# A vision block on one core: FFN square sums by ScalarE, GpSimd and one-column matmuls, and a new order of work

## Chip, core and metric

The kernel runs on one core of one Trainium2 chip, as one launch. The metric is the device time of the launch in microseconds (us), with the inputs in DRAM at its start and the whole output in DRAM at its end. "TensorE", "VectorE", "ScalarE", "GpSimd" and "SyncE" are the core's engines; the profile calls them PE, DVE, ACT, POOL and SP. PEld is TensorE's loading of weights.

## What is computed

32 images of 3 x 112 x 112 are cut into patches of 16 x 16 (49 tokens an image), embedded to 256 values a token, and go through an attention-like layer and a feed-forward layer (FFN), each with a layer norm ahead and a residual around. Cut to what matters:

```
h = patches(x) @ tok_W.T + tok_b
a = layernorm(h)                     # mean 0, variance 1 over the 256 values
h = h + a + ln(blended(a)) @ Wo + bo # blended: cumulative sums over the 49 tokens, weighted
                                     # by cos/sin of positions and of keys, gates, gelu, softmax
y = layernorm(h)
u = gelu(rmsnorm(y) @ ternary(w_up).T)     # 1024 values a token
out = h + rmsnorm(u) @ ternary(w_down).T
# rmsnorm(v) = v / (sqrt(mean(v * v)) + 1e-8)
# ternary(w): 1, 0 or -1 by |w| > 0.5 * mean(|w|)
```

The change is about the mean of `u * u` over the 1024 values of each token, and about the order of nearly all work.

## The kernel before

**Groups and tiles.** The tokens are worked on in four groups g = 0 to 3 of eight images (392 tokens); the second half of the kernel regroups them as tiles of 128 tokens, 384 a group and 416 in the last (three tiles, in the last a fourth of 32 rows). For accuracy most matmul operands are split into a 16-bit head and a 16-bit rest ("heads" by ScalarE, "rests" by VectorE), and a product takes two or three matmuls.

**Who does what.** Every engine has its own program, in which a helper is called for each step and group, in an order written out by hand at the program's end: GpSimd at lines 565 to 615, ScalarE 830 to 957, VectorE 1286 to 1443, TensorE 1702 to 1914, SyncE's DMA queue 409 to 469. Engines meet only by counting semaphores; an instruction waits in its queue and everything behind it waits too. PSUM is four pairs of banks, `P01`, `P23`, `P45` and `P67`, and tables such as `UP_AT` say which pair a step of a group uses. A pair is free for its next user once its last reader is done, and TensorE's program has waits for that between the calls.

**The start.** SyncE loads the token weights, the images (`load_x`, line 402), six attention weights (line 417), then the FFN weights `up_f` (line 419) and `dn_f` (line 421), 1 MB each, and then issues six DMA transposes (line 429) that flip the second half of the images for groups 2 and 3; a transpose waits for the pixels to be sorted, and for the embedding of groups 0 and 1 (`embedded`) to have read its target. TensorE embeds (`embed`, line 1487: six calls a group, six matmuls each, done for groups 0 and 1 first), transposes h to tokens on partitions (`h_to_T`), and VectorE takes the statistics (`stats_h`, line 1056); GpSimd takes the power, ScalarE normalises (`normalise_h`, line 662), VectorE adds the residual (`residual`, line 1073). The bias of the output projection is computed on TensorE (`output_bias`, line 1546) and copied by VectorE (line 1088). It is added to the residual by GpSimd for group 0 and by VectorE (`biased_h`, line 1067) for the other three.

**FFN weights.** ScalarE sums their absolute values (`weight_sums`, line 687), TensorE spreads the sum to all partitions (`weight_means`, line 1556), VectorE makes thresholds and ternary weights (`thresholds`, `ternary_below`, `ternary`, lines 1097 to 1115), TensorE transposes them.

**The middle.** For each group, VectorE multiplies and scans (`pos_terms`, `scan_pos`, `scan_kv`, a scan being a running sum over 784 elements a partition, line 1175), GpSimd multiplies and adds (`pos_products`, `pos_sum`, `kv_products`, `kv_sum`), ScalarE takes gelu, tanh and sines, TensorE projects (`project`, line 1560). `blend`, `z_to_F` and `attention_out` (line 1651) end the attention; `second_residual`, `stats_h2`, `normalise_h2` and `x2_to_F` (line 1663) lead into the FFN, which starts for a group when VectorE has done `x2_rests` (line 1244).

**The FFN.** A group's 1024 hidden values are computed in four blocks q. For each: `ffn_up(g, q)` (line 1667, eight matmuls into one PSUM pair), `ffn_gelus` (line 798, ScalarE, in place), `hidden_heads` (line 803, ScalarE, PSUM to SBUF) and `hidden_rests` (line 1248, VectorE), then `ffn_down(g, q)` (line 1690). The squares come by `gram` (line 1679): the hidden values of a tile of 128 tokens are multiplied with themselves, 128 x 128 products of which only the diagonal is wanted; VectorE's `square_sums` (line 1253) multiplies with a scaled identity `gmask` and reduces. Then GpSimd takes the root (`pow_ss`), VectorE the reciprocal (`output_factors`), and `outputs` (line 1274) scales the down result and adds the residual.

**Idle matmuls.** `keep_warm` (line 1450) and `fill_gap` (line 1455) multiply constants into a free bank, in the places where TensorE would wait.

Of the kernel before, what the change touches and what calls it, by code (L numbers as in the profile page):

```python
# [30 lines left out]
def vit_block_program(nc, x, tok_W, tok_b, phases, Wpv, bpv, Wk, bk, Wkv, bkv, Wg1, bg1, Wg2, bg2,  # L31
# [35 lines left out]
    with ExitStack() as ctx:  # L67
# [302 lines left out]
        TOKW_AT = (P23[:, 0, :], P67[:, 0, :], P45[:, 1, :])  # L370
        VEC_AT = P23[:, 0, :]
        TABLE_AT = P45[:, 1, :]
        BIAS_AT = P01
        THR_AT = (P67[:, 1, :], P01[:, 0, :])
        TERN_AT = (P23[:, 0, :], P23[:, 1, :], P23[:, 0, :], P23[:, 1, :])
        X_AT = (P01, P23, P45, P67, P23, P45)
        EMBED_AT = (P67, P01, P01, P67)
        HT_AT = (P23, P45, P45, P01)
        X1_AT = (P23, P45, P67, P23)
        G1_AT = (P23, P67, P23, P45)  # L380
# [1561 lines left out]
```

## Time and profile before

| | us |
|---|---|
| median of three runs | 200.01 |
| lowest and highest | 199.88, 201.25 |
| the profiled execution | 199.59 |
| its span, first to last instruction | 197.80 |

| engine | busy us in the span | share |
|---|---|---|
| TensorE | 187.6 | 95% |
| VectorE | 165.3 | 84% |
| ScalarE | 126.7 | 64% |
| GpSimd | 95.0 | 48% |

The profile is of one execution. Durations of rows are from start to modelled end; of instructions that follow each other on an engine, the end of one overlaps the start of the next, so the distance of two starts says what one costs. This holds most for matmuls, where the chain of waits gives the distances. Numbers such as L1567 are lines of the kernel; one line can serve many calls.

### The profile page before, as it was taken

To read this page: it belongs to the slowest core of one execution; us is meant where nothing else is said; L and a number is where in the kernel's file an instruction comes from. 1 tells how busy PE (TensorE), PEld (TensorE's weight loads), DVE (VectorE), ACT (ScalarE), POOL (GpSimd) and SP (SyncE) were. 2 spreads that over 40 slices of the span, in tenths; PEclk is the share of its full clock that TensorE was granted. 3 is DMA by queue.
4 is the path that set the end of the run, shared out by engine and by line. 5 is a ranking of instruction groups with operands and counts; after the bars stand their busy time and mean duration, and the time that the engine had idled before them with its cause. 6 is when DMAs were issued, how large, how long until landed. Compare 5 with 4: busy or idle time off the path is not lost.

```text
span 197.8 us, 3654 instructions
## 1 busy us (share of the span) xinstructions
PE 187.6 (95%) x1318; PEld 130.3 (66%) x1318; DVE 165.3 (84%) x385; ACT 126.7 (64%) x206; POOL 95.0 (48%) x67
## 2 busy tenths in 40 slices
PE   7799999899998999999999999899999999999991
PEld 2466567566665666665668767579859867875660
DVE  4277989799989999999999999999998879357333
ACT  0585799975486898966889494695177328637200
POOL 4012078174564873995798875990590033010020
PEclk9999999999999999999999999999999999999997
DMA  6999999990000000012221000000002000103002
GB/s 213 293 287 279 283 388 285 219 161 4 3 0 0 0 3 0 0 54 64 81 71 60 3 2 0 0 5 2 0 3 80 0 3 0 53 0 109 0 3 88
DMA packets 17710, 15.33 MB, mean 77 GB/s; under 512 B 10440, under 2 KB 16508, under 8 KB 17692
## 3 DMA queue, kind: packets, MB, share of 16 engines
q1 hardware_dynamic: 17396, 15.03, 28.2%
q8 instruction: 11, 0.18, 0.4%
q10 hardware_dynamic: 296, 0.06, 0.2%
q14 instruction: 7, 0.06, 0.1%
HBM read 9.47 MB, written 1.61 MB: 56 GB/s over the span
## 4 chain that ended last, share of the span: by engine, by line
PE 58%; DVE 18%; DMA 12%; issue 3%; SPq 3%; ACT 2%; POOL 1%; DVEq 0%
PE pair L1567 14%; PE pair L1697 11%; PE pair L1674 7%; DMA dn_f<-in_L_ffn_w_down_dram 6%; PE pair L1496 6%; PE pair L1687 6%; DMA arena<-in_x_dram 6%; DVE arena L1175 4%; DVE st L1050 3%; PE pair L1658 2%; PE pair L1520 2%; PE pair L1526 2%; DVE arena L1126 2%; SPq L417 2%; PE pair L1609 1%
## 5 line engine op out<-in xcount | busy, mean ns | idle before, releaser
L1567 PE MATMUL pair<-x_h,aw_h 128*128 128x392 f16 x88 | 29.3, 333 | 0.1
L1567 PE MATMUL pair<-x_h,aw_l 128*128 128x392 f16 x88 | 29.3, 332 | 0.0
L1567 PE MATMUL pair<-x_l,aw_h 128*128 128x392 f16 x88 | 29.2, 332 | 0.0
L1175 DVE TENSOR_TENSOR_SCAN arena<-inside,arena 128x784 f32<-128x784 f32 x16 | 28.8, 1813 | 0.0
L1496 PE MATMUL pair<-x_h,tokw_hl 128*128 128x392 f16 x96 | 25.2, 329 | 0.0
L1697 PE MATMUL pair<-dnT,arena 128*128 128x256 f16 (+1 forms) x208 | 24.9, 273 | 0.0
L801 ACT ACTIVATE pair<-pair 128x768 f32<-128x768 f32 (+1 forms) x16 | 13.0, 814 | 17.1 <-PE pair L1674 17.1
L1697 PEld LDWEIGHTS pair<-dnT,arena 128*128 128x128 f16 (+1 forms) x208 | 19.7, 98 | 4.0 <-issue 1.5
L1674 PE MATMUL pair<-x_h,upT 128*128 128x384 f16 (+1 forms) x64 | 21.1, 330 | 1.0 <-DVE arena L1165 0.9
L1674 PE MATMUL pair<-x_l,upT 128*128 128x384 f16 (+1 forms) x64 | 21.0, 329 | 0.0
L1250 DVE TENSOR_TENSOR arena<-pair,arena 128x768 f16<-128x768 f32 (+1 forms) x16 | 15.3, 968 | 4.5 <-ACT arena L808 4.4
L526 POOL TENSOR_TENSOR arena<-arena,table 128x784 f32<-128x784 f32 x8 | 14.9, 1864 | 6.9 <-DVE arena L1175 6.9
L1496 PE MATMUL pair<-x_l,tokw_hl 128*128 128x392 f16 x48 | 15.8, 329 | 0.0
L563 POOL TENSOR_TENSOR sr<-ss,p_half 128x3 f32<-128x3 f32 (+1 forms) x4 | 3.6, 890 | 22.6 <-DVE ss L1261 22.6
L555 POOL TENSOR_TENSOR zrs<-zve,p_minus_half 128x3 f32<-128x3 f32 (+1 forms) x4 | 4.2, 1043 | 20.4 <-DVE zve L1213 20.4
L1496 PEld LDWEIGHTS pair<-x_h,tokw_hl 128*128 128x128 f16 x96 | 9.5, 98 | 6.0
L808 ACT ACTIVATE arena<-pair 128x768 f16<-128x768 f32 (+1 forms) x16 | 13.0, 822 | 0.4
L1567 PEld LDWEIGHTS pair<-x_h,aw_l 128*128 128x128 f16 x88 | 8.6, 98 | 6.3
L1567 PEld LDWEIGHTS pair<-x_h,aw_h 128*128 128x128 f16 x88 | 8.6, 98 | 5.7 <-DVE x_h L1217 0.2
L1687 PE MATMUL pair<-arena 128*128 128x256 f16 (+1 forms) x104 | 12.3, 267 | 0.0
L1567 PEld LDWEIGHTS pair<-x_l,aw_h 128*128 128x128 f16 x88 | 8.6, 98 | 5.6 <-issue 0.2
L1687 PEld LDWEIGHTS pair<-arena 128*128 128x128 f16 (+1 forms) x104 | 9.3, 98 | 2.4 <-issue 1.1
(209 smaller groups left out, 463.9 us busy)
## 6 DMA issues: line engine op xcount, KB each, us to landing
arena<-in_x_dram SPq DMA_DIRECT2D x6, 784.0 KB, 7.7
up_f<-in_L_ffn_w_up_dram SPq DMA_DIRECT2D x1, 1024.0 KB, 10.3
dn_f<-in_L_ffn_w_down_dram SPq DMA_DIRECT2D x1, 1024.0 KB, 12.5
out_dram<-aw_f SPq DMA_DIRECT2D x4, 256.0 KB, 2.1
tokw_f<-in_L_tok_W_dram SPq DMA_DIRECT2D x1, 768.0 KB, 4.5
aw_f<-in_L_attn_Wg_dram SPq DMA_DIRECT2D x1, 512.0 KB, 8.0
out_dram<-aw_f SPq DMA_DIRECT2D x4, 128.0 KB, 2.7
aw_f<-in_L_attn_Wpv_dram SPq DMA_DIRECT2D x1, 256.0 KB, 7.6
```

The source lines that it names most:

```text
L526: nc.gpsimd.tensor_tensor(halves(m), halves(m), tab, ALU.mult).then_inc(pos_multiplied, 1)
L555: nc.gpsimd.tensor_tensor(zrs[:, g, 0:NTW[g]], zve[:, g, 0:NTW[g]], p_minus_half[:, 0:NTW[g]], ALU.pow).then_inc(zrs_done, 1)
L801: nc.scalar.activation(u, u, ACT.Gelu).then_inc(gelu_done, 1)
L808: nc.scalar.activation(ghl[:, 2 * q:2 * q + 2, 0, 0:TW[g]], UP_AT[g][q][:, :, 0:TW[g]], ACT.Copy).then_inc(g_head, 1)
L1050: ins = nc.vector.bn_stats(st[0:rows(t), t, :], src[0:rows(t), t * D:(t + 1) * D])
L1175: nc.vector.tensor_tensor_scan(m, inside[:, :], u, 0.0, ALU.mult, ALU.add).then_inc(done, 1)
L1250: nc.vector.tensor_tensor(ghl[:, 2 * q:2 * q + 2, 1, 0:TW[g]], UP_AT[g][q][:, :, 0:TW[g]], ghl[:, 2 * q:2 * q + 2, 0, 0:TW[g]], ALU.subtra ...
L1496: ins = mm(EMBED_AT[g][:, m, 0:TG].rearrange("p (w r) -> p w r", w=SIDE), w[:, j * D + m * 128:j * D + (m + 1) * 128], v[:, j, :].rearrang ...
L1567: ins = mm(images(o), w[:, at:at + 128], v, start=(n == 0), stop=(n == total - 1))
L1674: ins = mm(UP_AT[g][q][:, f % 2, 0:TW[g]], upT[:, k, f * 128:(f + 1) * 128], v[:, k, :], start=(i == 0), stop=(i == 2 * DH - 1))
L1687: ins = mm(o, v[:, 0, :], v, start=(f == 0 and t % 2 == 0), stop=(f == FC - 1 and t in (1, 2)))
L1697: ins = mm(wide(DOWN_AT[g])[0:n, t, :], ghl[:, f, a, t * 128:t * 128 + n], dnT[:, f, :], start=(f == 0 and a == 0 and t % 2 == 0), stop=(f ...
```

## The change

1. **Square sums.** `gram`, `gmask` and the diagonal reduction go. ScalarE squares each block out of PSUM (`hidden_squares`), GpSimd adds the four blocks (`square_adds`, three adds a group), TensorE multiplies the two halves of the sum with a column of 1/1024 (`square_totals`, one column for each tile and half), VectorE copies the result. The square sums lie in `up_t` and `dn_t`, the ternary weights' buffers, free by then.
2. **Idle matmuls.** `fill_gap` and its five calls (19 matmuls of 128 columns) go; `keep_warm` has 26 matmuls as before, in other places.
3. **DMA queue.** The six transposes are issued ahead of the two FFN weight loads.
4. **Order and banks.** The hand-written order of all engines and the tables of PSUM pairs are new. On ScalarE the weight sums stand behind the normalisation and the heads of groups 0 and 1, on VectorE the thresholds behind the residuals. The bias is added as before, by GpSimd for group 0, by VectorE for the other three.

The diff, cut:

```diff
-        hF = [sb(f"hF{i}", [128, DH, TG]) for i in range(2)]
+        hF_all = [sb(f"hF{i}", [128, DH, TW[-1]]) for i in range(2)]
+        sq_sum = [a[:, :].bitcast(F32)[:, 0:DH * TW[-1]].rearrange("p (h t) -> p h t", h=DH) for a in (up_t, dn_t)]
+        mean_col = sb("mean_col", [128, 1])
-        DOWN_AT = (P01, P67, P45, P23)
+        DOWN_AT = (P23, P45, P01, P23)
+        GRAM_AT = (P01[:, 0, :], P67[:, 0, :], P45[:, 0, :], P01[:, 0, :])
-        UP_AT = ((P45, P01, P67, P23), (P45, P67, P23, P45), (P23, P45, P01, P23), (P01, P23, P67, P45))
+        UP_AT = ((P45, P01, P45, P67), (P45, P67, P01, P23), (P01, P23, P67, P23), (P23, P45, P67, P01))
...
+            def square_adds(g, q):
+                pool.wait_ge(squared, NQ * g + q + 1)
+                if q > 1:
+                    pool.wait_ge(sq_added, 3 * g + q - 1)
+                s = sq_sum[g % 2][:, :, 0:TW[g]]
+                nc.gpsimd.tensor_tensor(s, s, (kvg, hF_all[0], kvg)[q - 1][:, :, 0:TW[g]], ALU.add).then_inc(sq_added, 1)
...
+            def hidden_squares(g, q):
+                act.wait_ge(gelu_done, NQ * g + q + 1)
+                if q == 0 and g > 1:
+                    act.wait_ge(totals_in_psum, g - 1)
+                elif q == 0:
+                    act.wait_ge(ternT_in_psum, 4)
+                elif q == 3:
+                    act.wait_ge(sq_added, 3 * g + 1)
+                elif g > 0:
+                    act.wait_ge(sq_added, 3 * g - (q - 1))
+                o = (sq_sum[g % 2], kvg, hF_all[0], kvg)[q]
+                nc.scalar.activation(o[:, :, 0:TW[g]], UP_AT[g][q][:, :, 0:TW[g]], ACT.Square).then_inc(squared, 1)
...
             def square_sums(g):
-                dve.wait_ge(gram_read, NQ * (g + 1))
...
+                dve.wait_ge(totals_in_psum, g + 1)
+                n = min(NTW[g], NW)
+                ins = nc.vector.tensor_copy(ss[:, g, 0:n], GRAM_AT[g][:, 0:n])
...
-            def gram(g, chunks):
...
+            def square_totals(g):
+                pe.wait_ge(sq_added, 3 * (g + 1))
+                for t in ((0, 1, 2) if NTW[g] == NW else (0, 1, 3, 2)):
+                    for k in range(DH):
+                        ins = mm(GRAM_AT[g][0:rows(t), t:t + 1], sq_sum[g % 2][:, k, t * 128:t * 128 + rows(t)], mean_col[:, :],
+                                 start=(t == 0 and k == 0), stop=(t == NW - 1 and k == DH - 1))
+                ins.then_inc(totals_in_psum, 1)
...
-            def fill_gap(at, n):
-                pe.wait_ge(dve_step, 1)
-                for _ in range(n):
-                    mm(at[:, 0:128], ones[:, :], ones[:, :], start=True, stop=True)
```

How the order moves, at three places. First SyncE's DMA queue, from the last attention weight (`Wo`) to the last transpose; `up_f` and `dn_f` are the FFN weights, `x_h` and `x_l` the targets of the transposes. Before:

```order
L417 DMA aw_f<-in_L_attn_Wo_dram 128x2x256
L419 DMA up_f<-in_L_ffn_w_up_dram 128x8x256
L421 DMA dn_f<-in_L_ffn_w_down_dram 128x2x1024
L429 DMA_TRANSPOSE x_h<-arena 128x14x112
L429 DMA_TRANSPOSE x_l<-arena 128x14x112
```

In the changed kernel:

```order
L420 DMA aw_f<-in_L_attn_Wo_dram 128x2x256
L428 DMA_TRANSPOSE x_h<-arena 128x14x112
L428 DMA_TRANSPOSE x_l<-arena 128x14x112
...
L430 DMA up_f<-in_L_ffn_w_up_dram 128x8x256
L432 DMA dn_f<-in_L_ffn_w_down_dram 128x2x1024
```

The two loads have moved behind all six transposes, and with them behind everything that a transpose waits for.

Second, VectorE's queue from group 0's offsets (`nmr`) to the start of the middle, `pos_terms(0)` (`arena<-pair,vec_s,table`). `thr` are the thresholds, `tokw_f<-up_f,thr` is `ternary_below(0)`, `res` the residual, `x_l<-pair,x_h` is `x1_rests`, `hF` is `h_bias`. Before:

```order
L1065 TENSOR_REDUCE nmr<-nr 98x4
L1099 TENSOR_REDUCE thr_sum<-pair 128x1
L1100 TENSOR_SCALAR thr<-thr_sum 128x1
L1101 TENSOR_SCALAR thr<-thr_sum 128x1
L1109 TENSOR_SCALAR tokw_f<-up_f,thr 128x2048
L1075 TENSOR_TENSOR res<-pair,ring_T 98x1024
L1070 TENSOR_TENSOR pair<-pair,bias_T 98x1024
L1114 SCALAR_TENSOR_TENSOR up_t<-up_f,thr,tokw_f 128x2048
L1079 TENSOR_TENSOR x_l<-pair,x_h 128x16x49
L1075 TENSOR_TENSOR res<-pair,ring_T 98x1024
```

In the changed kernel:

```order
L1124 TENSOR_TENSOR res<-pair,ring_T 98x1024
L1119 TENSOR_TENSOR pair<-pair,bias_T 98x1024
L1124 TENSOR_TENSOR res<-pair,ring_T 98x1024
L1128 TENSOR_TENSOR x_l<-pair,x_h 128x16x49
L1085 TENSOR_SCALAR hF<-pair,vec 128x7x56
L1148 TENSOR_REDUCE thr_sum<-pair 128x1
L1149 TENSOR_SCALAR thr<-thr_sum 128x1
L1150 TENSOR_SCALAR thr<-thr_sum 128x1
L1158 TENSOR_SCALAR tokw_f<-up_f,thr 128x2048
L1128 TENSOR_TENSOR x_l<-pair,x_h 128x16x49
L1163 SCALAR_TENSOR_TENSOR up_t<-up_f,thr,tokw_f 128x2048
```

The thresholds and the ternary weights now stand behind both residuals, group 0's `x1_rests` and group 2's `h_bias`.

Third, ScalarE's queue at the end, group 3's four FFN blocks (`pair<-pair` is gelu, `arena<-pair` the head; in the changed kernel the writes to `dn_t`, `kvg` and `hF` are the squares). Before, behind group 3's `x2_heads`, in turns four times over:

```order
L796 ACTIVATE x_h<-pair 128x832
L801 ACTIVATE pair<-pair 128x2x416
L808 ACTIVATE arena<-pair 128x2x416
L801 ACTIVATE pair<-pair 128x2x416
L808 ACTIVATE arena<-pair 128x2x416
```

In the changed kernel:

```order
L821 ACTIVATE pair<-pair 128x2x416
L834 ACTIVATE dn_t<-pair 128x832
L821 ACTIVATE pair<-pair 128x2x416
L840 ACTIVATE arena<-pair 128x2x416
L834 ACTIVATE kvg<-pair 128x832
L821 ACTIVATE pair<-pair 128x2x416
L840 ACTIVATE arena<-pair 128x2x416
L834 ACTIVATE hF<-pair 128x832
L821 ACTIVATE pair<-pair 128x2x416
L840 ACTIVATE arena<-pair 128x2x416
L834 ACTIVATE kvg<-pair 128x832
L840 ACTIVATE arena<-pair 128x2x416
```

Each block has three operations in place of two, and the next block's gelu goes ahead of this block's head.

## Rows read from the trace of the kernel before

**Rows 1.** The page, 40 equal slices: tenths busy, granted clock, DMA share.

```profile
PE   7799999899998999999999999899999999999991
...
DVE  4277989799989999999999999999998879357333
...
PEclk9999999999999999999999999999999999999997
DMA  6999999990000000012221000000002000103002
```

**Rows 2.** Stretch: length; busy us of PE, PEld, DVE, ACT, POOL; clock; DMA share; GB/s.

```profile
60.00:128.00 68.00, 66.89 (x439) 44.82 (x436) 66.86 (x132) 52.17 (x87) 50.98 (x27) 1.00 0.08 25
```

**Rows 3.** The chain of waits: start us, us, what.

```profile
83.55 0.83 PE pair L1618 x6
...
160.67 4.01 PE pair L1674 x24
...
172.38 2.73 PE pair L1687 x24
...
182.04 0.82 PE pair L1687 x8
...
184.81 2.88 PE pair L1687 x24
187.69 5.88 PE pair L1697 x48
```

**Rows 4.** The chain of waits where group 1's FFN starts.

```profile
140.68 0.84 issue
```

**Rows 5.** Timeline of the start, TensorE, ScalarE, VectorE: start us, us, what, idle before.

```profile
31.22 1.03 PE L1550 MATMUL pair<-aw_f,lnbb 128*98 128x256 f32 x4
...
33.75 0.28 PE L1558 MATMUL pair<-abs_sum,ones 128*128 128x4 f32 x2
...
36.22 0.35 PE L1558 MATMUL pair<-abs_sum,ones 128*128 128x4 f32 x2 [0.75 <-ACT dn_t L692]
...
35.98 3.73 ACT L668 ACTIVATE ring_T<-pair,nmr,nr 98x256 f32<-98x256 f32 x8
...
30.17 1.42 DVE L1042 BATCH_NORM_STATS2 st<-pair 98x6 f32<-98x256 f32 x4
...
35.30 0.15 DVE L1065 TENSOR_REDUCE nmr<-nr 98x4 f32<-98x8 f32 x1
...
36.94 1.28 DVE L1109 TENSOR_SCALAR tokw_f<-up_f,thr 128x2048 f16<-128x2048 f32 x1
38.13 1.22 DVE L1075 TENSOR_TENSOR res<-pair,ring_T 98x1024 f32<-98x1024 f32 x1
...
49.45 2.22 DVE L1126 SCALAR_TENSOR_TENSOR arena<-pair,vec_s,table 128x392 f32<-128x392 f32 x4
```

**Rows 6.** Groups of instructions: count, then busy us, mean ns, idle before.

```profile
L808 ACT ACTIVATE arena<-pair 128x768 f16<-128x768 f32 x12 | 9.6, 808 | 0.3
...
L532 POOL TENSOR_TENSOR arena<-arena 128x784 f32<-128x784 f32 x4 | 7.5, 1863 | 0.4 <-ACT arena L813 0.3
...
L1261 DVE CUSTOM_DVE_ANT_0 junk<-pair,gmask 128x256 f32<-128x256 f32 x12 | 5.1, 424 | 3.4 <-PE pair L1687 3.2
...
L1079 DVE TENSOR_TENSOR x_l<-pair,x_h 128x784 f16<-128x784 f32 x4 | 3.8, 959 | 0.0
```

**Rows 7.** Timeline of SyncE's DMA queue (SPq): start us, us to issue.

```profile
21.03 4.52 SPq L421 DMA_DIRECT2D dn_f<-in_L_ffn_w_down_dram  x1
25.68 4.77 SPq L429 DMA_TRANSPOSE x_h<-arena  x1
...
35.70 2.00 SPq L429 DMA_TRANSPOSE x_l<-arena  x1
```

**Rows 8.** DMA issues: count, KB each, median us from issue to landing.

```profile
up_f<-in_L_ffn_w_up_dram SPq DMA_DIRECT2D x1, 1024.0 KB, 10.3
```

**Rows 9.** Timeline of GpSimd, a key product beside a scan.

```profile
95.01 3.11 POOL L538 TENSOR_TENSOR arena<-arena,key_s 128x784 f32<-128x784 f32 x1 [3.41 <-DVE arena L1175]
```

More of the change, by code:

```diff
@@ L369, in vit_block_program @@
         BIASED_BY_POOL = (0,)
[L370 to L380, printed above, removed]
@@ L899, in _ @@
+            gelu_g1(2, 0)
+            gelu_g1(2, 1)
+            kv_carry(1)
+            z_heads(0)
+            denominator_squares(0)
+            gates(2)
+            key_sines(2)
+            gelu_bh(2)
+            tanh_key(3)
+            pos_carry(2)
+            key_magnitudes(3)
             denominator_squares(1)
-            tanh_key(3)
-            key_magnitudes(3)
             key_sines(3)
+            gelu_g1(3, 0)
+            kv_carry(2)
+            gelu_g1(3, 1)
             z_heads(1)
@@ L904, in _ @@
             token_carry(3)
-            gelu_g1(3, 0)
-            gelu_g1(3, 1)
-            scale_pos(2)
-            denominator_squares(2)
-            gelu_bh(3)
-            normalise_h2(0)
-            pos_carry(3)
-            gates(3)
-            x2_heads(0)
+            gates(3)
+            normalise_h2(0)
+            gelu_bh(3)
+            x2_heads(0)
+            pos_carry(3)
+            scale_pos(2)
             ffn_gelus(0, 0)
-            kv_carry(2)
+            hidden_squares(0, 0)
@@ L916, in _ @@
             hidden_heads(0, 0)
             ffn_gelus(0, 1)
+            hidden_squares(0, 1)
             hidden_heads(0, 1)
             ffn_gelus(0, 2)
+            hidden_squares(0, 2)
             hidden_heads(0, 2)
+            z_heads(2)
             ffn_gelus(0, 3)
+            hidden_squares(0, 3)
             hidden_heads(0, 3)
+            kv_carry(3)
             normalise_h2(1)
+            denominator_squares(2)
+            x2_heads(1)
             scale_pos(3)
-            kv_carry(3)
@@ L926, in _ @@
-            z_heads(2)
-            x2_heads(1)
             ffn_gelus(1, 0)
+            hidden_squares(1, 0)
             hidden_heads(1, 0)
             ffn_gelus(1, 1)
+            denominator_squares(3)
+            hidden_squares(1, 1)
+            ffn_gelus(1, 2)
             hidden_heads(1, 1)
-            ffn_gelus(1, 2)
+            hidden_squares(1, 2)
+            hidden_heads(1, 2)
             ffn_gelus(1, 3)
-            hidden_heads(1, 2)
-            hidden_heads(1, 3)
             normalise_h2(2)
@@ L1302, in _ @@
             h_bias(1)
-            table_copy()
+            output_bias()
             stats_h(0)
             stats_h(1)
-            output_bias()
             h_offsets(0)
-            thresholds(0)
             h_offsets(1)
-            thresholds(1)
-            ternary_below(0)
             residual(0)
             biased_h(1)
+            residual(1)
+            x1_rests(0)
+            h_bias(2)
+            thresholds(0)
+            ternary_below(0)
+            x1_rests(1)
             ternary(0)
-            x1_rests(0)
-            residual(1)
+            thresholds(1)
+            h_bias(3)
             ternary_below(1)
@@ L1864, in _ @@
+            pos_to_T(3)
             x2_to_F(1)
```

564 lines of the change are left out of this document (276 added, 288 removed).

## The prediction

> **What bounds the kernel now.** I read four views. The 40 slices [rows 1] say that TensorE is busy nearly throughout and at its upper clock level (10 tenths, 2.4 GHz), that VectorE is at 9 from slice 11 to slice 30, and that in the last ten slices VectorE falls to 3 while TensorE stays at 9. So there are two regimes. A stretch of the first [rows 2] puts a number to it: from 60 to 128 us VectorE is busy 66.9 of 68 us. "Busy" of TensorE is no measure of its load, because the ends of matmuls are modelled and overlap; the chain of waits tells its true pace [rows 3]: 24 up matmuls in 4.01 us, 24 Gram matmuls in 2.73, 48 down matmuls in 5.88, and from 160.67 to 193.57 us nothing but TensorE rows, each starting where the last ended. Hence: to about 141.5 us, when VectorE's `x2_rests(1)` is done and lets group 1's FFN begin (140.68 + 0.84 [rows 4]), the queue of VectorE sets the time; after it, TensorE does. The start is a third piece: TensorE asks for the second weight mean at 36.22 us, after ScalarE's absolute sums of the down weights, and these waited for their load, which left SyncE's queue late [rows 5, 7].
>
> **Gram matmuls out, squares in.** Of the four Gram blocks, block 0 stands before 141.5 us, where TensorE isn't the bound: worth nothing. Blocks 1 and 2 are 2.73 us each and block 3 is 0.82 + 2.88 = 3.70 [rows 3]; together 9.2 us leave TensorE's tail. What comes in there are four `square_totals` of 6 to 8 matmuls with one column. The nearest row is token logits, 6 such matmuls in 0.83 us [rows 3]; I take 0.65 each on average, 2.6 us (bounds: nothing, where they fall into a wait, and 1.1 for eight at that pace). VectorE loses 12 reductions of 0.42 us and reads 4 short copies instead [rows 6]: some 5 us, but all of it after 141.5 us, where VectorE has slack, so it is worth nothing. ScalarE gets 16 squares. No square of this size is in the trace; the same tile goes through a plain copy in 0.81 us [rows 6] and effectively 0.78 back to back; bounds 0.7 to 1.0, and 1.3 more each if squares needed a table of their own, against which stands that the small squares of `denominator_squares` run before already among the same functions. That is 12.6 us more for ScalarE. GpSimd gets 12 adds of 768 or 832 elements; adds of 784 take 1.86 us [rows 6], so 1.85 and 2.0.
>
> Does this stay off the path? Per FFN group ScalarE then has 12 x 0.78 for gelu, square, head plus about 3.2 for `normalise_h2`, `z_heads` and `x2_heads`: 12.6 us, against TensorE's up 5.3 + down 5.2 + output projection 2.7 + transposes 1.5 + totals 0.65 = 15.4. So groups 1 and 2 stay TensorE's. In group 3 a second chain runs beside TensorE: after the first up block, ScalarE has eleven operations to the last square (11 x 0.85 = 9.4), then an add of 2.0, the totals 0.8 and the last down block 1.96 (a third of 5.88), 14.2 us. TensorE alone needs 4.2 (three up blocks) + 1.3 + 7.8 (four down blocks) + 0.8 = 14.1. The two are even, so any delay on ScalarE or GpSimd shows there at once. From the new `out_done` and `g_rest` waits, one or two in a group, I put the new waits at 1.4 in all (bounds 0 and 3). On the other side the 0.84 us that TensorE waited from 140.68 on before `ffn_up(1, 0)` [rows 4] goes. The tail: -9.2 + 2.6 - 0.8 + 1.4 = **-6.0 us**. The 4.2 us from the last matmul's end (193.57) to the span's end stay.
>
> **Idle matmuls out.** 19 of 128 columns in five places, all of them before 128 us, where VectorE or a load is the bound: nothing gained (below, what a gap without them may cost). The three-group bias is already as the title says (`BIASED_BY_POOL` is `(0,)` in both): nothing.
>
> **Transposes ahead of the FFN weights.** Before, the down load sat 4.52 us in the issuing queue and the first transpose went out at 25.68 [rows 7]. Now the first waits only for `embedded[0]`, which the new order reaches after `embed(0, 1)`, at about 22.9. Six transposes of 2.0 us each (as the one at 35.70 [rows 7]) with the wait for `embed(0, 5)` at 29.2 before the fifth give 34.9; the up weights are issued at 34.9 and the down weights at 35.7, 14.7 us later than before. Landing: up took 10.3 us from issue with the transposes and the rest beside it [rows 8]. The bytes to move are the same as before, and the DMA engines were done with them at slice 9, about 44 us [rows 1]; so I take 42.5 for up and 44.5 for down, with 39 (if it starts at once) and 46 (10.3 and a bit) as bounds for up.
>
> **The head, step by step.** The last `embed` of groups 0 and 1 ends at 29.2. Then, one behind the other: output bias on TensorE 2.5 (31.22 to 33.75), its copy and both `stats_h` on VectorE 5.1 (30.17 to 35.30), `normalise_h(0)` 1.85 (half of 3.73) [rows 5]: 29.2 + 2.5 + 5.1 + 1.85 = 38.7 for `residual(0)`. Before it ran at 38.13, but with both thresholds (0.35 each) and `ternary_below(0)` (1.2, from 36.94 on) already done; the order now has them later. So VectorE is 0.6 + 1.9 = 2.5 us behind. The order rows show what follows to `pos_terms(0)`: the 11.3 us from 38.13 to 49.45 less 0.4 of waiting, plus what has come in: two `h_bias` and one `x1_rests` (0.9 each [rows 6]), both thresholds and the first `below`, together 15.5 us of work; with stalls of 0.7 (for `normalise_h(1)`) and 0.5 (for the sums of the late weights) that gives 55.4, where before it was 49.45 [rows 5] and would have been 52.1 with the same work done. The head **costs 3.2 us** (2.5 at the residual, 3.3 here, where all of it is in) on the queue that bounds. Some of it returns: before had 1.1 us of idle from 60 to 128 [rows 2] and some before 60 that the new order mostly fills (key, position and residual work of two groups now stand in pairs ahead of what waits). I give it 1.1 back: `x2_rests(1)` ends at 143.6 in place of 141.5, **+2.1 us**.
>
> **Sum.** +2.1 - 6.0 = -3.9 on a profiled execution of 199.59 us (span 197.80 and 1.79 around it): 195.7. The median of the runs shown, 200.01, is 0.4 above that execution, and I forecast a median: 196.1, **196.0 us** in round numbers.
>
> **Adds beside scans.** A key product on GpSimd, of the same size as the adds that take 1.86 us, took 3.11 us at 95.01, while VectorE scanned [rows 6, 9]; I take 1.85 for the new ones, since most of the twelve stand behind the last scan. The Trainium skill, GPSIMD Engine Reference, Key points, says that GpSimd shares its SBUF interfaces with VectorE and that the two contend when VectorE has two SBUF inputs. By that rule every add under a scan is stretched; the long row agrees with it.
>
> **Rivals.**
> 1. The head costs nothing net. VectorE's order only defers work (thresholds, `below`) that fills later idle time, and `x2_rests(1)` stays at 141.5. For: VectorE has over 1 us of idle and loses some more to slow scans. Against: 66.9 of 68 us leaves little to fill. Time: 196.0 - 2.1 = 193.9, less the 1.4 of new waits if they aren't met either: 192.5. I say 193.2, between the two.
> 2. The weights land late. Up lands 10.3 us after issue [rows 8], at 45.2 or 46: `weight_sums(0)` (2.5) ends 48.6 and `thresholds(0)`, in VectorE's queue at 45.2, holds everything behind it for 3.4 us: 199.4. For: the row itself; against: the 2 MB no longer stand beside the transposes but behind them.
> 3. Adds against scans. `square_adds(0, 1..3)` stand among group 3's products; each up to 1.3 us longer (3.11 - 1.86) [rows 9], and two of them delay `pos_sum(3)`, behind whose transposes `x2_to_F(1)` stands on TensorE: +2.6, 198.6. Against: only the group's last scans are left by then. The rule of the GPSIMD page above is this rival's.
> 4. Slower: the transposes block the queue. The first took 4.77 us to issue, with the FFN weights queued right before it [rows 7]. If all six go near that (say 4.2), the up weights go out at 48 and land at 52; the sums end at 54.6 instead of 45.2 and VectorE stands for up to 8.6 us at the thresholds, 204.6. It turns slower than before once up lands 4 us later than I have it, at 46.5, and by over 1% past 48.5. Against it: a later one took 2.00, with the down load's own 4.52 out of the way.
> 5. The clock. With no idle matmuls TensorE may drop to 1.2 GHz in a gap; at half the clock the 24 matmuls that took 4.01 us [rows 3] cost 4 more behind such a gap: 200.0. Against: before, TensorE idled 0.75 us at 36.22 [rows 5] with the clock staying up [rows 1], and my longest new gap is 1.2. The Trainium skill, TensorE: Matmul & The Clock Gate, Part 1, says that throttled is the default and activity releases it; the rows at full clock fit that so far.
>
> **How the numbers follow.** Forecast 0.43 (its own range 194.5 to 198), rival 1 0.22, rival 2 0.13, rival 3 0.08, rival 4 0.09, rival 5 0.05. 1% of 200.01 is 2 us, about what a measurement of this kernel can tell from no change. Faster (below 198.0): nearly all of the forecast and rival 1, 0.65. Same (to 202): rivals 2, 3, 5 and the forecast's edge, 0.22. Slower: rival 4 and the ends of 2 and 5, 0.13. The range takes in rivals 1 to 3 and 5: 191 to 200.5.
>
> **What would show it.** Right: up weights landing at 42 to 43, `residual(0)` near 38.7, `pos_terms(0)` near 55.4, `x2_rests(1)` ending near 143.6, then 50 us to the end with TensorE waiting under 2 us in the middle and almost none in the last group before `square_totals(3)`; the clock at 10 tenths all along. Wrong: VectorE waiting for the weight mean over 2 us; squares much over 0.85; ScalarE idle under 1 us a group in the tail, which would mean that it, not TensorE, paces it; GpSimd's adds over 2.5 us.

## The result and the profile after

The change made the kernel slower: 203.29 us median (201.31 to 205.18, 14 runs) against 199.83 (198.83 to 201.25, 14 runs), ratio 1.0167 with a 95% interval of 1.0137 to 1.0198. I had forecast 196.0 us and a range of 191.0 to 200.5. The medians keep every execution, while a ratio leaves out those over 1.5% above the fastest of their kernel; where the spread itself is the subject I give all three.

The page of after, 40 slices of 5.04 us; it answers to [rows 1]:

```profile
PE   7998999988699799978999998669898999999991
...
DVE  4379978587999897999999999999969698553523
...
PEclk9999999999999969996999999999999999999999
```

VectorE is still full in the middle and slack at the end. What [rows 1] does not have are two dips of the granted clock, in slices 15 and 19, and thin slices of TensorE at 11, 14 and 18. Stretches around the dips (length; busy us of PE, PEld, DVE, ACT, POOL; clock; DMA share; GB/s):

```profile
68.00:70.00 2.00, 0.89 (x10) 0.45 (x8) 2.00 (x4) 1.70 (x4) 0.66 (x1) 1.00 0.15 40
...
71.50:74.00 2.50, 2.50 (x9) 1.16 (x9) 2.50 (x3) 2.50 (x5) 1.96 (x1) 0.50 0.00 0
...
88.00:90.00 2.00, 1.30 (x9) 0.54 (x7) 2.00 (x4) 0.00 (x0) 1.92 (x2) 1.00 0.25 74
90.00:92.00 2.00, 1.49 (x11) 1.21 (x12) 1.74 (x7) 0.00 (x0) 1.96 (x2) 0.87 0.00 0
92.00:94.00 2.00, 2.00 (x8) 0.90 (x7) 2.00 (x5) 0.25 (x1) 1.40 (x1) 0.50 0.00 0
```

Each time TensorE stood for part of the time (busy 0.89 of 2.00 us, then 1.30 and 1.49), then worked without a break at 0.50, that is 1.2 GHz. The timeline shows who waited for it: VectorE, the engine that bounds this stretch.

```profile
68.94 0.62 PE L1671 MATMUL pair<-ident,dn_t 128*128 128x128 f16 x8 [0.68 <-ACT x_l L751]
70.33 0.84 PE L1655 MATMUL pair<-wdiff,x_l 128*128 128x1 f32 x6 [0.77 <-DVE x_l L1221]
71.10 0.47 PE L1658 MATMUL pair<-ident,x_l 1*128 1x1 f32 x3
71.51 0.51 PE L1604 MATMUL pair<-x_h,aw_h 128*128 128x392 f16 x1
...
80.22 2.23 DVE L1175 SCALAR_TENSOR_TENSOR arena<-pair,vec_s,table 128x392 f32<-128x392 f32 x4 [1.47 <-PE pair L1604]
...
105.83 2.66 DVE L1221 TENSOR_TENSOR_SCAN x_l<-inside,x_l 128x392 f32<-128x392 f32 x1
...
111.67 2.47 DVE L1224 TENSOR_TENSOR_SCAN arena<-inside,arena 128x784 f32<-128x784 f32 x1
...
147.04 0.95 DVE L1295 TENSOR_TENSOR x_l<-pair,x_h 128x768 f16<-128x768 f32 x1
```

The line L1604 at 71.51 is the same projection that took 0.33 us before the dip; the matmuls of `gate_hidden(1, 0)` and what follows come late, and `pos_terms(1)` stands 1.47 us. Then two scans take 2.66 and 2.47 us where their equals take 0.96 and 1.78. `x2_rests(1)` ends at 147.91 us (147.04 and 0.87 to the next start), 6.4 later than in before [rows 4]. The head, as in [rows 5] and [rows 7]:

```profile
22.99 3.82 SPq L428 DMA_TRANSPOSE x_h<-arena  x1
...
35.09 2.23 SPq L428 DMA_TRANSPOSE x_l<-arena  x1
37.37 1.08 SPq L430 DMA_DIRECT2D up_f<-in_L_ffn_w_up_dram  x1
...
43.55 0.63 ACT L712 ACTIVATE up_t<-up_f 128x512 f16<-128x512 f32 x1 [1.62 <-DMA up_f<-in_L_ffn_w_up_dram]
...
38.90 1.23 DVE L1124 TENSOR_TENSOR res<-pair,ring_T 98x1024 f32<-98x1024 f32 x1 [0.78 <-ACT ring_T L688]
...
46.65 0.16 DVE L1148 TENSOR_REDUCE thr_sum<-pair 128x1 f32<-128x4 f32 x1 [1.62 <-PE pair L1595]
```

`residual(0)` starts at 38.90 (predicted 38.7) and `pos_terms(0)` at 56.09 (55.4). The end is the chain of waits, against [rows 3]:

```profile
187.94 5.87 PE pair L1731 x48
193.81 1.54 PE pair L1720 x16
195.35 1.99 PE pair L1731 x16
```

From 147.91 to the span's end at 201.6 are 53.7 us, where before had 56.3: the tail gained 2.6 us, not 6.0.

### The profile page after: what moved, and what is told of

It is laid out like the page before. It is cut to its first block, busy times and chain, and to the rows that moved or that the text cites. A ratio compares the mean times of both kernels' runs of the same rounds, so it can differ in the third digit from the quotient of the medians.

```text
span 201.6 us, 3507 instructions
## 1 busy us (share of the span) xinstructions
PE 182.6 (91%) x1228; PEld 122.4 (61%) x1228; DVE 162.6 (81%) x365; ACT 138.9 (69%) x223; POOL 118.5 (59%) x77
## 4 chain that ended last, share of the span: by engine, by line
PE 42%; DVE 19%; DMA 9%; SPq 8%; issue 7%; ACT 7%; POOL 6%; DVEq 0%; POOLq 0%
PE pair L1604 12%; PE pair L1731 9%; PE pair L1711 8%; SPq L428 7%; DMA arena<-in_x_dram 6%; DVE arena L1224 4%; DMA up_f<-in_L_ffn_w_up_dram 3%; PE pair L1720 3%; PE pair L1533 3%; DVE arena L1175 2%; DVE up_f L1248 2%; DVE st L1099 2%; DVE pair L1200 2%; DVE arena L1214 2%; PE pair L1563 2%
## 5 line engine op out<-in xcount | busy, mean ns | idle before, releaser
L1604 PE MATMUL pair<-x_h,aw_h 128*128 128x392 f16 x88 | 30.6, 348 | 1.2 <-ACT x_l L751 0.6
L1604 PE MATMUL pair<-x_l,aw_h 128*128 128x392 f16 x88 | 30.5, 346 | 0.0
L1604 PE MATMUL pair<-x_h,aw_l 128*128 128x392 f16 x88 | 30.4, 346 | 0.0
L527 POOL TENSOR_TENSOR arena<-arena,table 128x784 f32<-128x784 f32 x8 | 17.1, 2146 | 22.6 <-DVE arena L1224 22.6
L1731 PE MATMUL pair<-dnT,arena 128*128 128x256 f16 (+1 forms) x208 | 25.5, 273 | 0.5 <-DVE arena L1299 0.4
L539 POOL TENSOR_TENSOR arena<-arena,key_c 128x784 f32<-128x784 f32 x4 | 9.6, 2408 | 7.1 <-DVE arena L1224 7.1
L1604 PEld LDWEIGHTS pair<-x_h,aw_h 128*128 128x128 f16 x88 | 8.9, 101 | 8.0 <-issue 1.1
L1604 PEld LDWEIGHTS pair<-x_h,aw_l 128*128 128x128 f16 x88 | 9.0, 102 | 7.0 <-issue 1.3
L1604 PEld LDWEIGHTS pair<-x_l,aw_h 128*128 128x128 f16 x88 | 8.9, 101 | 6.7 <-issue 1.8
L751 ACT ACTIVATE x_l<-pair,vec 128x392 f32<-128x392 f32 x8 | 4.6, 586 | 11.2 <-PE pair L1604 11.2
L1711 PEld LDWEIGHTS pair<-x_h,upT 128*128 128x128 f16 x64 | 6.3, 99 | 9.4 <-DVE arena L1299 2.3
L567 POOL TENSOR_TENSOR dn_t<-dn_t,kvg 128x768 f32<-128x768 f32 (+1 forms) x4 | 7.5, 1879 | 7.4 <-ACT kvg L834 7.4
```

The source lines that it names most:

```text
L527: nc.gpsimd.tensor_tensor(halves(m), halves(m), tab, ALU.mult).then_inc(pos_multiplied, 1)
L539: nc.gpsimd.tensor_tensor(halves(m), halves(m), key[g % 2][:, :, :, 1:PADL], ALU.mult).then_inc(kv_multiplied, 1)
L567: nc.gpsimd.tensor_tensor(s, s, (kvg, hF_all[0], kvg)[q - 1][:, :, 0:TW[g]], ALU.add).then_inc(sq_added, 1)
L1604: ins = mm(images(o), w[:, at:at + 128], v, start=(n == 0), stop=(n == total - 1))
L1711: ins = mm(UP_AT[g][q][:, f % 2, 0:TW[g]], upT[:, k, f * 128:(f + 1) * 128], v[:, k, :], start=(i == 0), stop=(i == 2 * DH - 1))
L1731: ins = mm(wide(DOWN_AT[g])[0:n, t, :], ghl[:, f, a, t * 128:t * 128 + n], dnT[:, f, :], start=(f == 0 and a == 0 and t % 2 == 0), stop=(f ...
```

## The experiments

Twelve kernels, each timed against before on the same chip. They ran on four chips, on which the median of before lay between 199.48 and 200.09 us. Those that add lines shift the line numbers a little.

**1. Idle matmuls back into the changed kernel.**

```diff
+            fill_gap(P01[:, 0, :], 4)
             token_logits(0)
...
+            pe.wait_ge(x1_rest, 3)
+            fill_gap(P45[:, 0, :], 4)
             pe.wait_ge(pos_scaled, 1)
...
+            pe.wait_ge(blend_done, 1)
+            fill_gap(P67[:, 0, :], 3)
             token_logits(1)
+            fill_gap(P67[:, 1, :], 3)
```

> The changed kernel with idle matmuls of 128 columns put back into gaps for which a free PSUM bank exists: 4 ahead of token_logits(0), 4 ahead of the wait for pos_scaled, 3 ahead of and 3 behind token_logits(1). Theory A (gaps let TensorE fall to 1.2 GHz at 71.5 and 91.5 us, and part of it reaches VectorE's queue): granted clock 1.00 in 71.5 to 74 and 92 to 94, the 1.47 us wait of pos_terms(1) down to under 0.3, time 1.5 to 2 us less: about 201.5, and a smaller spread. Rival B (the dips lie under VectorE's queue): clock back, time within 0.5 us of 203.2. Rival C: the idle matmuls hold up what is waited for, 0.5 to 1 us more.

Measured: 201.08 us median (200.23 to 204.47), ratio 1.0077 (1.0039 to 1.0115): 2.2 us less than the changed kernel. The stretches of the profiled execution:

```profile
48.00:50.00 2.00, 2.00 (x8) 0.98 (x7) 2.00 (x3) 2.00 (x8) 0.00 (x0) 0.52 0.00 0
50.00:52.00 2.00, 2.00 (x10) 0.91 (x8) 2.00 (x1) 1.98 (x4) 0.00 (x0) 0.63 0.00 0
...
70.00:74.00 4.00, 3.86 (x30) 2.92 (x29) 4.00 (x4) 4.00 (x8) 1.30 (x2) 1.00 0.04 15
...
92.00:94.00 2.00, 2.00 (x15) 1.27 (x14) 2.00 (x4) 0.58 (x1) 1.81 (x1) 1.00 0.00 0
```

`pos_terms(1)`, which stood 1.47 us in the changed kernel, starts without a wait:

```profile
79.54 2.23 DVE L1175 SCALAR_TENSOR_TENSOR arena<-pair,vec_s,table 128x392 f32<-128x392 f32 x4
```

Where idle matmuls were put, the clock holds; in this execution it fell instead at 48 us, behind the 1.92 us in which TensorE waited for the first weight sums. Theory A holds for the gain but not for the spread, which stayed at 4.2 us (3.9 in the changed kernel). The open gap is only part of the reason: the slowest execution, 204.47 us, did have a lower mean clock (0.980), but three others took 202.05 to 203.08 us at 0.999 to 1.000. What the trace of before does without its idle matmuls is the next run.

**2. Before without its idle matmuls** (the five `fill_gap` calls out).

> The kernel before without its 19 idle matmuls (38 rows), nothing else. Theory A: a dip to 1.2 GHz somewhere between 69 and 75 us or at 118 to 130, where the idle matmuls stood, and 1 to 2 us more, 201 to 202. Rival B: no dip or one that VectorE's queue hides, within 0.3 us of 199.8. If B holds here and A holds for the changed kernel, then it is the new order of TensorE's queue that made the gaps long enough, not the missing matmuls by themselves.

Measured: 201.79 us median (198.85 to 204.92) against 200.09 (198.93 to 201.15); ratio 1.0028 (0.999 to 1.0066). The best execution is as good as before's best, the median is 1.7 us worse and the spread is almost three times as wide. The clock fell neither at 69 nor at 118 but here, behind a wait for the second weight mean, where before has six idle matmuls:

```profile
37.38 0.36 PE L1558 MATMUL pair<-abs_sum,ones 128*128 128x4 f32 x2 [2.09 <-ACT dn_t L692]
```

and the stretch after it:

```profile
38.00:40.00 2.00, 2.00 (x7) 0.88 (x6) 2.00 (x4) 2.00 (x6) 0.00 (x0) 0.50 1.04 197
```

So neither A nor B as I had put it (the median is in A's range, the dip is elsewhere and not in every execution): the idle matmuls do not make the kernel faster, they keep slow executions from happening.

**3. Before with the transposes first** (SyncE's order only).

> The kernel before with only SyncE's order changed: six transposes ahead of the two FFN weight loads. Theory D (the late weights cost the head 1.6 us in the changed kernel, and more in an order made for early ones): up lands at 43 to 44 us in place of 31, the first weight mean moves from 33.8 to about 46, and since thresholds and ternary_below(0) stand ahead of residual(0) in VectorE's queue here, 6 to 10 us are lost: 206 to 210. Rival E (VectorE finds other work): under 2 us lost, under 202.

Measured: 213.58 us (212.18 to 214.61), ratio 1.0668 (1.0629 to 1.0708). Theory D, and more than its price:

```profile
42.46 0.63 ACT L692 ACTIVATE up_t<-up_f 128x512 f16<-128x512 f32 x1 [12.11 <-DMA up_f<-in_L_ffn_w_up_dram]
...
45.70 0.16 DVE L1099 TENSOR_REDUCE thr_sum<-pair 128x1 f32<-128x4 f32 x1 [11.03 <-PE pair L1558]
```

ScalarE's weight sums stand ahead of `normalise_h(0)` in this order, so 12.11 us of waiting for the load go straight into VectorE's queue.

**4. The changed kernel with the weights first again** (SyncE's order undone).

> The changed kernel with SyncE's order undone: FFN weights first, transposes behind them. Theory D: the wait of 1.6 us for the weight mean at 46.65 goes and nothing takes its place: 201.6. Rival F (the transposes then come late for the positions of the second half of the embedding, which this order asks for earlier): the first transposes land some 3 us later, embed(2, 0) waits, and the time is 203 or more.

Measured: 207.96 us (205.63 to 209.35), ratio 1.035 (1.0301 to 1.0399), 4.7 us worse than the changed kernel. Rival F, in a stronger form:

```profile
35.98 0.50 PE L1533 MATMUL pair<-x_h,tokw_hl 128*128 128x392 f16 x1 [4.10 <-DMA x_l<-arena]
```

The new order puts `embed(2, 0)`, which needs the transposed pixels, between `h_to_T(0)` and `h_to_T(1)`, so group 1's part of the head waits behind it, and `residual(0)` starts at 43.90 instead of 38.90. The DMA order and the order of the engines are one decision: either alone costs 5 to 14 us.

**5. The squares path alone, in the order of before.** Everything of the path goes in (buffers, `hidden_squares` right behind each `ffn_gelus`, the adds of group 0 behind `pow_gc(3)`, those of the others ahead of `pow_z(3)`, `pow_ss(2)` and `pow_ss(3)`), totals about where the Gram blocks stood. Two other calls move a little: `ffn_down(1, 3)` ahead of group 2's later up blocks, `second_residual(3)` ahead of `square_sums(1)`.

```diff
             ffn_gelus(0, 0)
+            hidden_squares(0, 0)
             hidden_heads(0, 0)
...
-            gram(0, range(NQ))
+            square_totals(0)
```

> The kernel before with the squares path alone: Gram matmuls and their reductions out, 16 squares on ScalarE, 12 adds on GpSimd, four totals; the order of everything else, SyncE's queue and the idle matmuls stay. Theory G (the squares path by itself is worth the 9.2 us of Gram less 5.4 for totals of two rows a call, and about 1 for new waits): 3 us less than before, 197. Rival H (the path by itself loses: ScalarE and GpSimd in series hold the tail): 200 to 202. Rival I (as I first sized it, totals at 2.6): 194.

Measured: 212.12 us (210.14 to 214.06), ratio 1.0623 (1.0558 to 1.0687). All three theories fell; H had the sign, not the size. One wait that shows is at a shared buffer: the fourth square waits for the first add, and the fourth head stands behind it.

```profile
134.85 0.81 ACT L834 ACTIVATE kvg<-pair 128x768 f32<-128x768 f32 x1 [2.15 <-POOL up_t L567]
135.56 0.81 ACT L840 ACTIVATE arena<-pair 128x768 f16<-128x768 f32 x1
```

The stretch around it:

```profile
128.00:148.00 20.00, 16.44 (x112) 13.84 (x113) 13.67 (x28) 10.77 (x19) 13.89 (x10) 0.83 0.01 2
```

TensorE then has gaps of 0.76 and 2.05 us and the clock falls to 0.83 over 20 us; group 1's up block starts at 148.05 instead of 141.5. The tail from there is 60.2 us, 3.9 more than before's, and the clock falls once more in it, at 183 us, behind a wait of 2.01 us. How the 12 us divide between the buffer, ScalarE's longer queue, the places of the totals and the clock was not tried. In this place in the old order the path does not pay; whether another place in it would, no run shows.

**6. Totals in f16**, the last of three adds written as f16.

```diff
-        mean_col = sb("mean_col", [128, 1])
+        mean_col = sb("mean_col", [128, 1], F16)
+        sq16 = [hF_all[1][:, i, :].bitcast(F16).rearrange("p (h t) -> p h t", h=DH) for i in range(2)]
...
-                nc.gpsimd.tensor_tensor(s, s, (kvg, hF_all[0], kvg)[q - 1][:, :, 0:TW[g]], ALU.add)
+                nc.gpsimd.tensor_tensor(s if q < 3 else sq16[g % 2][:, :, 0:TW[g]], s, (kvg, hF_all[0], kvg)[q - 1][:, :, 0:TW[g]], ALU.add)
```

> The changed kernel with the last of the three adds written as f16, so that the totals are single-pass matmuls with a short weight load. Theory J (an f32 call costs two rows and 0.19 us of load each; f16 is one row at 0.098): each square_totals falls from 1.23 to 1.54 us to 0.6 to 0.8, and 2.0 to 2.6 us leave the tail: 200.9. Rival K (the totals stand in waits, so TensorE waits elsewhere instead): totals shorter, time within 0.7 us of 203.2.

Measured: 200.47 us (197.14 to 203.46), ratio 0.9946 (0.9911 to 0.9981): 2.8 us less than the changed kernel, though the median is still above that of before on this chip, 199.73. The groups of the totals in the two kernels (count, then busy us, mean ns, idle), first the changed kernel's, one of its two buffers:

```profile
L1720 PEld LDWEIGHTS pair<-mean_col,up_t 128*128 128x128 f32 x24 | 2.8, 191 | 0.3 <-issue 0.3
L1720 PE MATMUL pair<-mean_col,up_t 128*128 128x1 f32 x24 | 2.9, 247 | 0.0
```

and this run's, both buffers:

```profile
L1721 PE MATMUL pair<-mean_col,hF 128*128 128x1 f16 (+1 forms) x26 | 1.4, 165 | 0.0
L1721 PEld LDWEIGHTS pair<-mean_col,hF 128*128 128x128 f16 (+1 forms) x26 | 1.3, 96 | 0.5 <-issue 0.3
```

Those 24 rows are 12 calls: an f32 matmul is two rows, each with its own load of 0.19 us; an f16 one is a single row with a load of 0.096. Four totals of 1.42, 1.23, 1.26 and 1.54 us (5.45) become 0.29 us of matmul rows each (0.51 for the last). `x2_rests(1)` to the end is 51.4 us here, against 53.7: 2.3 us by this alone. Theory J. This profiled execution had no dip of the clock (1.000), although TensorE has the same gaps of 0.68 and 0.77 us around 70 us as in the changed kernel.

**7. The same in the order of before** (run 5 with f16 totals).

> The kernel before with the squares path alone and f16 totals. Theory G plus J: 3 + 2.3 us less than before, 194.5, the version that beats both. Rival K: no more than 0.7 us below the same with f32 totals.

Measured: 208.69 us (206.58 to 209.93), ratio 1.0411 (1.0359 to 1.0463). J's part is there (3.4 us below run 5), G's is not.

**8. Without the adds.** All twelve and the waits for them are out, so the totals are those of the first block's squares alone.

```diff
-            square_adds(0, 1)
...
-                pe.wait_ge(sq_added, 3 * (g + 1))
+                pe.wait_ge(squared, NQ * (g + 1))
```

> The changed kernel without its 12 adds on GpSimd: each group's totals are taken of the first chunk's squares alone (a quarter of the hidden sum of squares is computed, three quarters are left out). Theory L (adds under VectorE's scans and rests contend for the SBUF and hold GpSimd's queue: the three add rows at 2.9 to 3.3 us, pow_z(2) late at 148.66): the scans beside them fall back to 1.8 us a pair's half, x2_rests(1) ends 0.5 to 1.5 us sooner and the tail loses its 1.59 us wait for zrs: 1.5 to 2.5 us less, 201 to 201.7. Rival M (the adds are off the path altogether): within 0.5 us of 203.2. The long rows at 105.83 and 111.67 us, which stand beside products and not adds, must stay under both.

Measured: 200.88 us (199.29 to 202.52), ratio 1.0052 (1.0022 to 1.0082), 2.4 us less than the changed kernel. That reads like L, but most of it is the clock. At a mean clock of 0.990 or 0.991 seven executions took 200.04 to 201.68 us, where four of the changed kernel at 0.989 to 0.991 took 201.31 to 201.56; at 0.982 and 0.983 two took 202.33 and 202.52, where six at 0.981 to 0.983 took 202.63 to 204.29. In the profiled executions the tail is 53.3 us in place of 53.7. So the adds cost 0.3 us in the tail and, by these few executions, 0.3 to 1 us in all at equal clock. A wait in the tail of the changed kernel, of `second_residual(2)` for `pow_z(2)`, is gone in this run, and with it went no more than these 0.3 us. In the changed kernel it reads:

```profile
149.65 1.27 DVE L1274 SCALAR_TENSOR_TENSOR tokw_f<-pair,zrs,tokw_f 128x256 f32<-128x256 f32 x3 [1.59 <-POOL zrs L556]
```

A slow scan is still there without the adds:

```profile
109.25 3.13 DVE L1208 TENSOR_TENSOR_SCAN arena<-inside,arena 128x784 f32<-128x784 f32 x1
```

The scan of 1.97 us at 143.44 in the changed kernel takes 1.78 here. Why the clock held more often here was not found.

**9. f16 totals and idle matmuls in every long gap:** run 6 and run 1, with 5 idle matmuls ahead of `weight_means(0)` and 3 ahead of `ternary_to_F(0, 0)`.

> The changed kernel with f16 totals, the idle matmuls of the earlier run, and two more sets: 5 ahead of weight_means(0) (the wait at 44 to 46 us, behind which the clock of that earlier run fell instead) and 3 ahead of ternary_to_F(0, 0). Theory A: with every long gap filled the clock stays at 1.00 in nearly all runs, the spread of 6 us shrinks to about 2, and the two gains add: 200.5 - 2.2 = 198.3, below before. Rival N (the clock still falls somewhere, in another gap): spread stays at 4 to 6 us, median 199.5 to 200.5.

Measured: 198.19 us (197.41 to 199.86), ratio 0.9937 (0.9911 to 0.9964). Theory A to 0.1 us: against run 6 the median falls by 2.3 and the spread from 6.3 to 2.45 us.

**10. The up load alone ahead of the transposes.**

```diff
+            sp.dma_start(up_f[:, :].rearrange("p (f d) -> p f d", f=FC),
+                         w_up.rearrange("(f p) d -> p f d", p=128)).then_inc(up_loaded, 16)
             for c in range(C):
```

> The changed kernel with the up weights' load alone back ahead of the transposes, the down weights' behind them. Theory D (the late up load costs the head 1.6 us; the down load's long stay in the queue, 3.7 to 4.5 us, is what delayed the transposes): up lands near 31, the 1.62 us wait of VectorE for the weight mean goes, the first transpose is issued at most 1 us later, and the time is 1 to 1.6 us less, 201.6 to 202.2. Rival O (1 MB ahead of the transposes delays the pixels that embed(0, 4) waits for, as with both loads ahead, where TensorE waited 4.1 us): 204 to 206.

Measured: 203.05 us (199.19 to 204.93), ratio 1.0044 (0.9997 to 1.009). No clear gain; neither theory's numbers came. Two executions, at a mean clock of 0.994, took 199.19 and 199.31 us, less than any of the changed kernel, whose clock was 0.991 at best; the profile is of the first.

```profile
19.84 1.24 SPq L422 DMA_DIRECT2D up_f<-in_L_ffn_w_up_dram  x1
22.27 6.64 SPq L430 DMA_TRANSPOSE x_h<-arena  x1
```

With 1 MB queued ahead the first transpose took 6.64 us to issue instead of 3.82 (6.26 in run 11, which has the same queue). `residual(0)` came at 39.81 instead of 38.90, and ScalarE reached its sums only at 43.01, where it had waited until 43.55 before. The waits change places.

**11. All three together.**

> All three together: f16 totals, idle matmuls, up load first. Theories A and D: 198.3 - 1.3 = 197.0, the fastest of all. Rival O: 200 or more.

Measured: 199.14 us (198.36 to 201.19), ratio 0.9982 (0.9952 to 1.0011): with the clock held, the early up load costs 0.9 us against run 9. The transposes belong first in this order.

**12. Fewer idle matmuls.**

```diff
-            fill_gap(P45[:, 0, :], 4)
+            fill_gap(P45[:, 0, :], 2)
             pe.wait_ge(pos_scaled, 1)
...
-            pe.wait_ge(blend_done, 1)
-            fill_gap(P67[:, 0, :], 3)
             token_logits(1)
```

> The fastest kernel so far (f16 totals and all idle matmuls) with fewer of them: 2 in place of 4 ahead of the wait for pos_scaled, none ahead of token_logits(1). Theory P (those idle matmuls, 0.66 us just ahead of token_logits(1), held it up: VectorE waited 1.38 us for its logits where it waits 0.26 in the changed kernel): that wait falls to under 0.4 and the time to 197.3, if the clock still holds at 1.00. Rival Q (with the gap open again the clock falls behind it in some of the executions): the fastest runs are near 196.5, but the spread grows from 2.5 to over 4 us and the median is 198 to 199.

Measured: 197.41 us (196.59 to 198.49, 6 runs), ratio 0.9878 (0.9833 to 0.9922). Theory P; this one beats both kernels. Six executions are few, but all lie below 198.5 us, with a mean clock of 0.996 to 1.000. The same wait in run 9 and, below it, here:

```profile
89.63 0.22 DVE L1187 TENSOR_SCALAR powers<-pair,small 128x3 f32<-128x3 f32 x1 [1.38 <-PE pair L1664]
```

```profile
90.39 0.22 DVE L1187 TENSOR_SCALAR powers<-pair,small 128x3 f32<-128x3 f32 x1 [0.27 <-PE pair L1664]
```

Its granted clock (the figure behind the five busy times) is at 1.00 over all the stretch of the gaps:

```profile
44.00:94.00 50.00, 46.49 (x326) 31.97 (x325) 46.77 (x80) 37.41 (x65) 26.11 (x14) 1.00 0.13 41
```

## Why the prediction was wrong, step by step

The 3.8 us between the two profiled spans (201.6 and 197.8) against the steps of the sum:

| step | predicted | measured |
|---|---|---|
| head, at `pos_terms(0)` | +3.2 | +4.0 |
| returned by `x2_rests(1)` | -1.1 | -1.4 |
| clock, and what came late behind it | 0 | +3.8 |
| tail | -6.0 | -2.6 |
| sum | -3.9 | +3.8 |

**Head: right, 0.7 short.** 56.09 against 52.1 for before with the same work done. The wait for the late weights was 1.62 us where I had 0.5; the up load landed at 43.55, not 42.5. The miss is no larger than what executions differ by: with the same head, runs 6 and 8 reach `pos_terms(0)` at 57.02 and 55.91.

**Return: right once the clock is taken out.** Run 12, whose clock held, needs 88.0 us from `pos_terms(0)` (56.84) to the end of `x2_rests(1)` (144.82). Before needed 92.07, less 2.65 for the two `h_bias` and the one `x1_rests` that it still does in that time and the changed kernel has behind it, so 89.4.

**Clock: the step that failed.** "Idle matmuls out: nothing gained" priced them as work under a full VectorE and put their purpose into rival 5 at a chance of 0.05. The changed kernel needs 91.8 us over the same stretch as run 12's 88.0. Run 12 has idle matmuls and f16 totals, but neither is needed for this: the profiled executions of run 6, without idle matmuls, and of run 10, without either and with only the up load moved, kept their clock too and both need 87.9. Where the 3.8 us lie can be read from the rows of the changed kernel: `pos_terms(1)` stood 1.47 us for TensorE, which worked at 0.50, and the two slow scans took 1.70 and 0.69 us more than their equals, together 3.86.

The slow scans come from a race with GpSimd. The same two instructions in the changed kernel and, below, in run 6:

```profile
105.82 1.84 POOL L546 TENSOR_TENSOR x_h<-arena 128x784 f32<-128x784 f32 x1
105.83 2.66 DVE L1221 TENSOR_TENSOR_SCAN x_l<-inside,x_l 128x392 f32<-128x392 f32 x1
```

```profile
105.13 0.96 DVE L1222 TENSOR_TENSOR_SCAN x_l<-inside,x_l 128x392 f32<-128x392 f32 x1
105.23 2.51 POOL L547 TENSOR_TENSOR x_h<-arena 128x784 f32<-128x784 f32 x1
```

The one that starts first takes its usual time; the other ends a little less than its own time after the end of the first (0.83 us for the scan in the changed kernel, 1.65 for the sum in run 6). Run 8's scan of 3.13 us began behind a sum of GpSimd, which took 1.86 us; in run 6 their equals start the other way round, and the sum is the long one:

```profile
108.87 1.86 POOL L533 TENSOR_TENSOR arena<-arena 128x784 f32<-128x784 f32 x1 [0.51 <-ACT arena L829]
```

```profile
109.31 1.78 DVE L1225 TENSOR_TENSOR_SCAN arena<-inside,arena 128x784 f32<-128x784 f32 x1
109.50 3.26 POOL L534 TENSOR_TENSOR arena<-arena 128x784 f32<-128x784 f32 x1
```

So a shift of some 0.1 us on VectorE became 1.7 us. In the new order these slow scans stand in the profiled executions of the changed kernel and of runs 4 and 8, just the three whose clock began a dip between 89 and 95 us. The old order has two milder ones (1.47 and 2.16 us in before), which also began behind a GpSimd row. That the late TensorE work made the shift fits this, but it was not varied by itself.

The mean granted clock of each execution is on record beside its time. Of one and the same code, the times in us (number of executions):

| mean clock | changed kernel | run 6 | run 10 | run 2 |
|---|---|---|---|---|
| 0.994 to 1.000 | none | 197.14, 198.41 | 199.19, 199.31 | 198.85 |
| 0.987 to 0.992 | 201.31 to 201.56 (4) | 199.03 to 199.40 (3) | 201.54 to 202.66 (3) | 200.25 to 203.28 (6) |
| 0.978 to 0.986 | 202.63 to 204.29 (6) | 200.42 to 203.46 (7) | 202.90 to 203.85 (6) | 201.28, 202.59 |
| 0.966 to 0.977 | 203.56 to 205.18 (4) | none | 204.93 | 202.81 to 204.92 (3) |

A table like this does not say what is cause and what is effect. Runs 9 and 12 say more: with idle matmuls put into the gaps of run 6, all 18 executions were at 0.994 or more, and the median fell by 2.3 and 3.1 us.

Rival 5's mechanism was right as far as that the clock would fall in a gap and cost time. Its price of 4.0 us is near the 3.8 measured by luck: it counted matmuls at half the clock on TensorE, and the time was lost on VectorE, in one wait and two scans. My argument against it, that TensorE had idled 0.75 us in before without a drop [rows 5], looked at single gaps, and at gaps up to 1.2 us, where the longest was 1.52; here two of 0.68 and 0.77 us stood close together with short work between them, and in the other runs gaps of 1.92 and 2.09 us preceded a drop. The Trainium skill, TensorE: Matmul & The Clock Gate, Part 1, says that a measured ramp depends on the run because the monitor runs free of the kernel; the same code here fell in some executions and held in others (mean clock 0.966 to 0.991 over 14 of the changed kernel, 0.978 to 1.000 over 12 of run 6).

**Tail: a term mis-sized and one too hopeful.** The totals were sized from L1618 x6 in 0.83 us [rows 3] as six matmuls. They were three f32 calls, two rows each. So `square_totals` cost 5.45 us, not 2.6, which is 2.85 of the 3.4 missing; f16 gives back 2.3. Where the rest, 0.6 to 1.1 us, went is open. A wait I had not listed, `second_residual(2)` standing 1.59 us for `pow_z(2)`, which GpSimd's queue holds behind group 3's product, is worth 0.3 at most by run 8. The squares (0.78 to 0.88 us, no table of their own) and most adds (1.81 and 1.95) were as predicted, and so was group 3's close race: the last add ended at 193.07, the totals began at 193.81.

**The rivals.** 1 did not come. 2 came in part: the thresholds waited 1.62 us, 1.1 more than forecast, where it had 3.4. 3 had the right contention and the wrong victims: adds beside scans took 2.9 to 3.3 us, which is worth little by run 8, but two scans behind older sums of GpSimd cost 2.4. The Trainium skill, GPSIMD Engine Reference, Key points, says that GpSimd shares its SBUF interfaces with VectorE and that the two contend when VectorE has two SBUF inputs; the rows of the race above agree with it, as these scans read two SBUF tiles. 4 did not come: the transposes issued in 1.5 to 3.8 us. No rival combined the clock with the totals, and these two are most of the difference between 196 and 203.

**Still open:** what decides whether the clock falls behind a given gap, since the same gaps brought a dip in one execution and none in another; why VectorE came 0.1 us later to the race after a dip; and the rest of the tail.

## What to carry to other kernels

Matmuls that compute nothing cannot be priced by the engine that bounds: they are insurance, and what they are worth shows in the spread and the median, not in the best execution. Put them where TensorE waits, and keep them from delaying what is waited for (run 12). Before sizing a new instruction from an old row, find out how many calls the row stands for, above all in f32. Where GpSimd and VectorE meet on long operations with SBUF inputs, look at which of them starts first, for 0.1 us can decide it. And an edit made inside a new order, such as a queue's, cannot be judged by undoing it alone: both orders here lose 5 to 14 us with the other's DMA queue.

## What the hardware showed that I had not expected

- The granted clock fell to 0.50 for about 3.4 us at a time behind TensorE waits of 0.7 to 2.1 us, in some executions of the same code and not in others; where two idle stretches followed each other, neither was longer than 0.8 us.
- An f32 matmul of one column: two rows of 0.10 to 0.12 us each by distance, each with a 0.19 us load (1.54 us for 8 calls). In f16: 6 calls in 0.29 us of rows.
- A VectorE scan and a GpSimd sum that overlapped did not share the time: the one that started first kept its usual time (scan 0.96 and 1.78 us, sum 1.84 and 1.86), the other took 2.5 to 3.3 us.
- The first transpose sat in the issuing queue for 3.8 to 5.3 us with no FFN load ahead of it, 6.3 and 6.6 with one, 4.8 to 4.9 with both, so the time does not simply grow with what is queued.
